# The edge step of a graph kernel in a layout of 32-column units, with linear2 ahead of the second turn and more VectorE operands in PSUM

### What does this kernel compute?

```python
h_s = s @ lin1_ws * a                       # per node, 64
h_v = einsum('nci,cd->ndi', v, lin1_wv) * a # per node, 32 x 3
w = silu(edge_scalars @ fc_w1) @ fc_w2      # per edge, 64 -> 64 -> 224
w1, w2, w3, w4, w5 = split(w, [64, 128, 160, 192])
es, ev = h_s[src], h_v[src]
e0, e1 = edge_attr[:, :1], edge_attr[:, 1:4]
mid_s = concat([w1 * es * e0, w4 * einsum('eci,ei->ec', ev, e1)])
mid_v = concat([(w2 * es)[:, :, None] * e1[:, None, :],
                w3[:, :, None] * ev * e0[:, :, None],
                w5[:, :, None] * cross(ev, e1[:, None, :])])
agg_s, agg_v = segment_sum(mid_s, dst), segment_sum(mid_v, dst)
pre_s = s @ sc_ws * a + agg_s @ lin2_ws * a
pre_v = einsum(v, sc_wv) * a + einsum(agg_v, lin2_wv) * a
y = x + concat([silu(pre_s[:, :64]), sigmoid(pre_s[:, 64:]) * pre_v])
```

### What was edited?

- The messages lie in 14 units of 32 columns in another order, so that each of a tile's four segment-sum products has 160 columns; before, three had 160 and one 192. The sums are 320 columns wide, not 352, written and copied in strided units. The rows of the linear2 weights follow.
- TensorE does linear2 of the step before ahead of the second turn, not behind it.
- VectorE copies the iota once and the edge attributes of each step into unused columns of PSUM, and reads them there. The third silu writes its result over its input in PSUM, and the splits read it there. The buffer `hidden` is gone.
- VectorE's order in a step is attributes, messages, weighings, splits, first add, one-hots (two steps ahead), second add; before, it was messages, first add, one-hots (one step ahead), second add, weighings, splits.
- New waits follow: `weights` waits for VectorE's weighings of its step, `hidden` for the one-hots and splits before it.

```diff
...
+IOTA_AT = PAIRS * P
+EA_AT = WNUM
 TILES = STEPS * STEP_TILES
...
-M_C, M_A, M_FY, M_FZ, M_DX, M_DY, M_B, M_DZ, M_FX, MSG = 0, 96, 160, 192, 224, 256, 288, 352, 384, 416
+U_C, U_A, U_FY, U_DX, U_FZ, U_B, U_DY, U_FX, U_DZ, UNITS = 0, 3, 5, 7, 8, 9, 10, 12, 13, 14
+MSG = NV * UNITS
...
-SUM_X, SUM_GAP, SUM_Z, SUM_0, SUM_Y, SUMS = 0, 160, 192, 0, 160, 352
-TURNED_AT = (0, 224, 96)
-B_ROW = (32, 32, 64)
-CROSS = ((0, 0, 2, -1), (0, 96, 1, 1), (1, 96, 0, -1), (1, 0, 2, 1), (2, 0, 1, -1), (2, 32, 0, 1))
+SUMS = 10 * NV
+TURNED_AT = (0, 6 * NV, 3 * NV)
+B_SLOT = (2, 1, 0)
+CROSS = ((0, 0, 1, -1), (0, 96, 2, -1), (2, 0, 0, 1), (2, 96, 1, 1), (1, 0, 2, 1), (1, 96, 0, -1))
 BANK = 512
...
-        hid=sb("hidden", [P, 2, PAIRS * P]),
...
                 act.activation(b["hid2"][0:64, u, 0, :], ps[0:64, :], ACT.Silu, scale=scale)
-                act.activation(b["hid2"][64:128, u, 1, :], ps[64:128, :], ACT.Silu, scale=scale)
-                act.activation(b["hid"][:, u, :], ps, ACT.Silu, scale=scale).then_inc(b["hid_ok"], 1)
+                act.activation(b["hid2"][64:128, u, 1, :], ps[64:128, :], ACT.Silu, scale=scale)\
+                   .then_inc(b["high_ok"], 1)
+                act.wait_ge(b["high_ok"], step + 1)
+                act.activation(ps, ps, ACT.Silu, scale=scale).then_inc(b["hid_ok"], 1)
...
                     act.wait_ge(b["turn_mm"], 2 * step - 1 + half)
-                act.activation(b["sums"][:, half, :], b["sum_ps"][half][:, 0:SUMS], ACT.Copy)\
+                act.activation(b["sums"][:, half, :].rearrange("p (t k c) -> p t k c", t=2, c=NV),
+                               b["sum_ps"][half][:, 0:SUMS].rearrange("p (k t c) -> p t k c", t=2, c=NV), ACT.Copy)\
                    .then_inc(b["sum_ok"], 1)
...
-            for step in range(AHEAD):
+            hidden(0, 0)
+            weigh(0, 0)
+            for step in range(1, AHEAD):
                 hidden(0, step)
-            weigh(0, 0)
             steps(act, body)
...
         def _(dve):
             def onehots(i, n):
...
                     b["hot"][:, :, :],
-                    k["iota"][:, :].unsqueeze(1).broadcast_to([P, STEP_TILES, SLOTS]),
+                    b["hid_ps"][:, IOTA_AT:IOTA_AT + SLOTS].unsqueeze(1).broadcast_to([P, STEP_TILES, SLOTS]),
                     k["rel"][:, bass.ds(step * STEP_TILES, STEP_TILES)].unsqueeze(2)
...
+            def attributes(n):
+                dve.tensor_copy(b["w_ps"][:, EA_AT:EA_AT + 4 * STEP_TILES],
+                                b["est"][:, n % RING, PAIRS * P:EST_COLS]).then_inc(b["ea_ok"], 1)
             def weigh(i, n, p):
                 step = RING * i + n
-                dve.wait_ge(b["hot_ok"], step + 1)
-                if n >= 2:
-                    dve.wait_ge(b["sum_mm"], 2 * step - 2)
-                ea = b["est"][:, n % RING, PAIRS * P:EST_COLS].rearrange("p (t c) -> p t c", c=4)
+                if p == 0:
+                    dve.wait_ge(b["hot_ok"], step + 1)
+                    dve.wait_ge(b["ea_ok"], step + 1)
+                    if n >= 2:
+                        dve.wait_ge(b["sum_mm"], 2 * step - 2)
+                ea = b["w_ps"][:, EA_AT:EA_AT + 4 * STEP_TILES].rearrange("p (t c) -> p t c", c=4)
                 dve.tensor_tensor(
                     b["s"][:, n % 2, 2 * p:2 * p + 2, :, :],
-                    b["hot"][:, 2 * p:2 * p + 2, :].unsqueeze(2).broadcast_to([P, 2, 4, SLOTS]),
-                    ea[:, 2 * p:2 * p + 2, :].unsqueeze(3).broadcast_to([P, 2, 4, SLOTS]), ALU.mult)\
+                    ea[:, 2 * p:2 * p + 2, :].unsqueeze(3).broadcast_to([P, 2, 4, SLOTS]),
+                    b["hot"][:, 2 * p:2 * p + 2, :].unsqueeze(2).broadcast_to([P, 2, 4, SLOTS]), ALU.mult)\
                     .then_inc(b["s_ok"], 1)
...
                     dve.wait_ge(b["sum_mm"], 2 * step - 2)
-                m = b["msg"][:, n % 2, :, :]
+                m = b["msg"][:, n % 2, :, :].rearrange("p t (u c) -> p t u c", c=NV)
                 w = b["w_ps"][:, :].rearrange("p (t c) -> p t c", t=STEP_TILES)
...
-                def blocks(v, at, count, stride, width):
-                    near = v[:, :, at // stride * stride:at // stride * stride + count * stride]
-                    off = at % stride
-                    return near.rearrange("p t (k c) -> p t k c", k=count)[:, :, :, off:off + width]
-                dve.tensor_tensor(
-                    blocks(m, M_A, 2, M_B - M_A, NS), blocks(w, W_AB, 2, NS, NS),
-                    g[:, :, 0:NS].unsqueeze(2).broadcast_to([P, STEP_TILES, 2, NS]), ALU.mult)
-                for at, of, first, count in ((M_C, W_C, 0, 3), (M_DX, W_D, 0, 2), (M_FY, W_F, 1, 2),
-                                             (M_DZ, W_D, 2, 1), (M_FX, W_F, 0, 1)):
-                    last = dve.tensor_tensor(
-                        blocks(m, at, count, NV, NV),
-                        w[:, :, of:of + NV].unsqueeze(2).broadcast_to([P, STEP_TILES, count, NV]),
-                        blocks(g, NS + NV * first, count, NV, NV), ALU.mult)
-                last.then_inc(b["msg_ok"], 1)
-            def split(i, n):
-                step = RING * i + n
-                dve.wait_ge(b["hid_ok"], step + 1)
+                w1, w2 = (w[:, :, at:at + NS].rearrange("p t (k c) -> p t k c", c=NV) for at in (W_AB, W_AB + NS))
+                es = g[:, :, 0:NS].rearrange("p t (k c) -> p t k c", c=NV)
+                ev = g[:, :, NS:FEAT].rearrange("p t (k c) -> p t k c", c=NV)
+                def vectors(units, of, comps):
+                    count = len(range(UNITS)[units])
+                    return dve.tensor_tensor(
+                        m[:, :, units, :], w[:, :, of:of + NV].unsqueeze(2).broadcast_to([P, STEP_TILES, count, NV]),
+                        ev[:, :, comps, :], ALU.mult)
+                dve.tensor_tensor(m[:, :, U_A:U_A + 2, :], w1, es, ALU.mult)
+                dve.tensor_tensor(m[:, :, U_B:U_B + 3:2, :], w2, es, ALU.mult)
+                vectors(slice(U_C, U_C + 3), W_C, slice(0, 3))
+                vectors(slice(U_DX, UNITS, 3), W_D, slice(0, 3))
+                vectors(slice(U_FY, U_FZ + 1, 3), W_F, slice(1, 3))
+                vectors(slice(U_FX, U_FX + 1), W_F, slice(0, 1)).then_inc(b["msg_ok"], 1)
+            def split(i, n, t):
+                step = RING * i + n
+                if t == 0:
+                    dve.wait_ge(b["hid_ok"], step + 1)
                 u = n % 2
-                for t, first, second in ((0, slice(0, 64), slice(64, 128)), (1, slice(64, 128), slice(0, 64))):
-                    last = dve.tensor_sub(b["hid2"][second, u, t, :], b["hid"][first, u, :],
-                                          b["hid2"][first, u, t, :].bitcast(F32))
-                last.then_inc(b["split_ok"], 1)
+                first, second = ((slice(0, 64), slice(64, 128)), (slice(64, 128), slice(0, 64)))[t]
+                dve.tensor_sub(b["hid2"][second, u, t, :], b["hid_ps"][first, 0:PAIRS * P],
+                               b["hid2"][first, u, t, :].bitcast(F32)).then_inc(b["split_ok"], 1)
...
                 step = RING * i + n
+                if left >= 1:
+                    dve.wait_ge(b["w_mm"], step + 1)
+                    attributes(n + 1)
                 messages(i, n, left)
+                if left >= 1:
+                    weigh(i, n + 1, 0)
+                    weigh(i, n + 1, 1)
                 if n >= 1:
                     at = bases(2 * step - 2, 2)
+                if left >= 2:
+                    split(i, n + 2, 0)
+                    split(i, n + 2, 1)
+                if n >= 1:
                     if n >= 2:
...
                     add(0, at[0])
-                if left >= 1:
-                    onehots(i, n + 1)
+                if left >= 2:
+                    onehots(i, n + 2)
                 if n >= 1:
...
                     add(1, at[1])
-                if left >= 1:
-                    for p in range(PAIRS - 1):
-                        weigh(i, n + 1, p)
-                if left >= 2:
-                    split(i, n + 2)
-            for ps in b["sum_ps"]:
-                dve.memset(ps[0:64, SUM_GAP:SUM_Z], 0.0)
+            dve.tensor_copy(b["hid_ps"][:, IOTA_AT:IOTA_AT + SLOTS], k["iota"][:, :]).then_inc(b["iota_ok"], 1)
             dve.memset(b["out_ps"][0:OUTS, 0:2 * P], 0.0).then_inc(b["zeroed"], 1)
+            dve.wait_ge(b["iota_ok"], 1)
             onehots(0, 0)
             dve.wait_ge(b["est_in"][0], 16)
+            attributes(0)
             for p in range(PAIRS - 1):
                 weigh(0, 0, p)
-            split(0, 0)
-            split(0, 1)
+            for step in range(2):
+                split(0, step, 0)
+                split(0, step, 1)
+            onehots(0, 1)
             dve.wait_ge(b["zeroed"], 1)
...
                 pe.wait_ge(b["est_in"][n % RING], 16 * (i + n // RING + 1))
+                pe.wait_ge(b["hot_ok"], step if n >= 1 else 1)
                 if n >= 1:
```

(33 more changed lines are left out.)

### What does the profiler show before the change?

One profiled execution on the slowest core, in us unless ns is written; L12 is line 12 of the kernel. 1 busy time (PEld: TensorE's weight loads), 2 busy tenths in 40 slices (PEclk: granted clock), 3 DMA queues, 4 the chain that ended last, 5 costly groups with the idle time before them and its releaser, 6 DMA issues. The chain is left out here.

```text
span 2310.4 us, 63895 instructions
## 1 busy us (share of the span) xinstructions
PE 2244.1 (97%) x21698; PEld 1930.0 (84%) x21698; DVE 1812.1 (78%) x3942; ACT 1495.0 (65%) x4190; POOL 1614.6 (70%) x1622
## 2 busy tenths in 40 slices
PE   5979999999999999999999999999999999999997
PEld 4758888888888888888888888888888888888885
DVE  6757788887888887888877888877888877888867
ACT  3856666666666666666666666666666666666655
POOL 0157777777777777777777777777777777777726
PEclk9989999999999999999999999999999999999995
DMA  4533333333333333333333333333333333333319
GB/s 121 169 88 94 88 88 89 88 89 92 89 88 86 86 87 89 86 86 86 86 89 88 86 86 86 87 90 86 87 86 87 87 90 86 87 86 87 87 37 280
DMA packets 156091, 217.30 MB, mean 94 GB/s; under 512 B 32640, under 2 KB 128832, under 8 KB 156048
## 3 DMA queue, kind: packets, MB, share of 16 engines
q0 software_dynamic: 77392, 136.17, 23.7%
q1 hardware_dynamic: 78368, 79.81, 12.7%
q10 hardware_dynamic: 288, 0.85, 0.1%
HBM read 200.65 MB, written 16.06 MB: 94 GB/s over the span
## 5 line engine op out<-in xcount | busy, mean ns | idle before, releaser
L576 POOL DMA_INDIRECT gathered<-h_table,src_sb x1563 | 1556.7, 996 | 528.7 <-issue 417.2
L650 ACT ACTIVATE weighted_onehot<-onehot,edge_stream 128x64 f32<-128x64 f32 x2088 | 527.3, 335 | 280.0 <-DVE onehot L677 280.0
L717 DVE TENSOR_TENSOR messages<-weights_ps,gathered 128x384 f32<-128x384 f32 (+2 forms) x1305 | 574.9, 506 | 0.0
L819 PE MATMUL sums_ps_b<-messages,weighted_onehot 128*64 128x160 f32 (+1 forms) x6264 | 549.9, 308 | 0.0
L819 PE MATMUL sums_ps_a<-messages,weighted_onehot 128*64 128x160 f32 (+1 forms) x6264 | 523.4, 310 | 0.0
L819 PEld LDWEIGHTS sums_ps_b<-messages,weighted_onehot 128*64 128x64 f32 x6264 | 476.0, 136 | 17.6
L735 DVE TENSOR_TENSOR acc<-acc,out_ps 96x128 f32 x524 | 147.0, 281 | 404.1 <-PE out_ps L857 403.7
L819 PEld LDWEIGHTS sums_ps_a<-messages,weighted_onehot 128*64 128x64 f32 x6264 | 432.5, 137 | 29.7 <-issue 0.2
L800 PE MATMUL weights_ps<-fc,hidden_parts 128*128 128x224 f32 x3132 | 414.5, 282 | 3.4 <-DVE messages L717 3.4
L800 PEld LDWEIGHTS weights_ps<-fc,hidden_parts 128*128 128x128 f32 x3132 | 372.9, 193 | 4.2 <-issue 4.2
L837 PEld LDWEIGHTS turned_ps<-ident,sums 128*128 128x128 f32 x1566 | 161.9, 141 | 237.7 <-ACT sums L630 165.1
(11 more groups left out here) (95 smaller groups left out, 1364.4 us busy)
## 6 DMA issues: line engine op xcount, KB each, us to landing
edge_stream<-in_edge_stream SPq DMA_DIRECT2D x261, 204.0 KB
gathered<-h_table,src_sb POOLq DMA_INDIRECT x1563
xin<-in_x SPq DMA_DIRECT2D x24, 320.0 KB, 3.5
h_table<-rows POOLq DMA_DIRECT2D x24, 320.0 KB, 4.4
x_again<-in_x SPq DMA_DIRECT2D x24, 320.0 KB, 4.6
y<-out_rows SPq DMA_DIRECT2D x24, 320.0 KB, 3.9
dst_i<-in_dst SPq DMA_DIRECT2D x1, 783.0 KB, 6.4
src_sb<-in_src ACTq DMA_DIRECT2D x1, 783.0 KB, 6.6
```

The lines of the kernel that those rows point to most:

```text
L576: pool.indirect_dma_start(b["rows"][:, slot, t, :], None, table[:, :], bass.IndirectOffsetOnAxis(ap=of, axis=0)).then_inc(b["rows_in"][slo ...
L650: last = act.activation(b["s"][:, n % 2, t, c, :], b["hot"][:, t, :], ACT.Copy, scale=b["est"][:, n % RING, at:at + 1])
L717: last = dve.tensor_tensor(blocks(m, at, count, NV, NV), w[:, :, of:of + NV].unsqueeze(2).broadcast_to([P, STEP_TILES, count, NV]), blocks ...
L819: last = pe.matmul(out, lhs, rhs, start=start, stop=stop, skip_group_check=True)
```

### How fast was the old version?

| | us |
|---|---|
| median of three runs | 2315.76 |
| the profiled execution | 2312.56, span 2310.4 |
| TensorE busy | 2244.1 (97% of the span) |
| VectorE busy | 1812.1 (78%) |
| ScalarE busy | 1495.0 (65%) |
| GpSimd busy | 1614.6 (70%) |
| granted TensorE clock, 150 to 2200 us | 1.00 of full speed |
| one copy of the turned sums on ScalarE, mean | 0.489 |
| one silu on ScalarE, mean | 0.484 to 0.491 |
| VectorE's six message products of a step, first start to last end (1201.44 to 1204.51 us) | 3.07 |
| one gather on GpSimd, and the issue time before it | 0.95 and 0.30 |

### What was expected?

TensorE paced the kernel at 8.11 us a step; alone it would then need 7.52 us, but a new loop across engines holds steps to 7.84 us, 0.27 us less, 70 us over 261 steps: 2246 us, range 2180 to 2290 us.

### Faster or slower?

The edit saved 2.8% of the run time.

The changed kernel takes 2249.98 us (median of four runs, 2248.86 to 2250.84) against 2315.64 us for the kernel before: a ratio of 0.9718, with an interval of 0.9706 to 0.973, or 66 us less. The profiled execution has a span of 2248.5 us.

A forecast was written before the change was run, and what follows sets the result against it.

The forecast's parts named there:

- TensorE paces the kernel before: TensorE's step of 8.11 us, 261 times, is nearly the whole time; VectorE, ScalarE and GpSimd have idle time in each.
- 160 columns save 0.32 us a step: Segment sums on TensorE: 160 columns for 168 on average save about 0.16 us a window, 0.32 us a step.
- Linear2 ahead of the turn saves 0.27 us: On TensorE, linear2 fills the pause before the second turn: 0.69 us of load wait, 0.27 us counted as a gap.
- TensorE's own pace: TensorE alone, after both savings, would need about 7.52 us a step, and the kernel 2162 us.
- The loop: Second turn through ScalarE and VectorE to TensorE's weights two steps on: 7.16 + 8.5 = 15.7 us, 7.84 us a step.
- Operands in PSUM: VectorE's operands in PSUM hardly change its durations; they relieve GpSimd, not the limit, whose six gathers need about 7.5 us.
- The way to a slower kernel: Splits or silu fall behind ScalarE's weighing, adding over 1 us: step 8.3 us, kernel near 2360 us; chance of slower 0.08.

### Why was the prediction right in its time and wrong in one step?

The kernel was forecast at 2246 us, with TensorE's savings half eaten by a new loop across engines; it took 2249.98 us. The main cause of the measured outcome is the narrower segment sums, less what the new loop of waits took back. With the narrower sums alone the kernel took 2231.6 us, 83 us less than before. With linear2 ahead of the second turn as well it took 2171.9 us, 60 us less again. The rest of the change (VectorE's new order, its operands in PSUM and the waits that come with them) then costs 78 us, and 2250 us are left.

- **TensorE paces the kernel before: right.** Narrower sums and linear2 ahead of the turn shorten TensorE's work and its pause, and the kernel became shorter by just that; VectorE, ScalarE and GpSimd followed. GpSimd waited for the messages in 162 of some 186 steps before, so it had time left:

```profile
POOL gathered L576 <- DVE messages L717: 90.3, 162, 0.6
```

- **160 columns save 0.32 us a step: right in size, but its working gives half of that.** The forecast took 70 ns for a record of 168 columns on average and put the saving at 0.16 us a window. In proportion to the columns, 160 for 168, 1.69 us becomes 1.61, which is 0.08 us a window and 0.16 us a step. The measured saving is the larger one: from the first window's sums to the first turn it was 3.73 us (1.69 and 2.04 us) and is 3.41 us with the narrower sums alone, and the step fell from 8.05 to 7.74 us. It would fit if the products into the upper 64 partitions (352 columns a tile before, 320 now) and those into the lower 64 (320 both times) run side by side, so that only the longer half counts: 32 of 352 columns of 3.73 us are 0.34 us, an estimate. No run here tests that.
- **Linear2 ahead of the turn saves 0.27 us: a little high.** In the old order it saved 60 us, or 0.23 us a step. TensorE's own pace was put at 7.52 us a step and 2162 us, and measured at 7.51 us and 2171.9 us; the forecast took its 0.59 us from a step of 8.11 us, one of the long ones, while the mean step before is 8.05 us.
- **The loop: right, and shown.** The forecast was that the second turn, its copy, ScalarE's weighing, the one-hots, the messages and VectorE's weighing come to 8.5 us, that they start 7.16 us into a step, and that they so hold two steps to 15.7 us, 7.84 us each. In the two steps of the timeline it was 7.25 us and then 8.26 us, 15.5 us in all; turn and copy, put at 1.15 us, took 0.91 us. The weights waited in every second step, and a step took 7.79 us on average. With ScalarE's weighing moved ahead of its copy, so that the one-hots no longer wait for the turn, the kernel took 2191.0 us. With linear2 behind the turn again, which gives TensorE its pause back but shortens the loop, it took 2244.7 us. Thus the two edits to the order cancel each other: the place of linear2 earns 60 us in the old order and nothing in the new one. There is some luck in the 4 us between forecast and result: the step before (8.11 for 8.05 us) and the step after (7.84 for 7.79 us) were both put about 0.05 us too long, and the time was worked out from their difference.
- **Operands in PSUM: half right.** VectorE's durations hardly moved, as forecast: the weighing 689 to 677 ns, the one-hots 559 to 557, the splits 553 to 556. The step that failed is that they only relieve GpSimd, which isn't the limit, as six gathers need about 7.5 us. In the kernel before, a gather took 996 ns on average, so six with their issue times took 7.8 us, and 7.5 us holds only where no gather is stretched. In the new order that decides: with both operands in SBUF the changed kernel took 2281.3 us, 31 us more, a gather took 1015 ns and not 945, and the messages waited for rows. The forecast put these operands at nothing, and its time came out all the same because the changed kernel has them. They don't pay for the new order, though, since the old one runs at 2171.9 us with both operands in SBUF.
- **The way to a slower kernel** (splits or silu behind ScalarE's weighing, 8.3 us a step) didn't come about: the splits stood ahead of the one-hots' wait in every step read.

What stays open: of the 78 us the moved weighing gives back 59. The other 19 us lie nearly all in the steps, 7.57 us on average against 7.51 us. In every second one the weights still start 0.11 us after VectorE's weighing has ended. The timeline there reads as a shorter loop of the same kind, which starts at the product of the hidden layer and not at the second turn: from that product over its three silus, ScalarE's weighing, the one-hots, the messages and VectorE's weighing to the weights it is 9.79 us (1206.62 to 1216.41 us). No run takes that loop apart. Nor does any show why both operands in SBUF stretch one gather of six to 1.4 us or more in one order of the work and none in the other.

### What carries over to other kernels?

Count a loop of waits over as many steps as it spans, and add up its durations before moving work: a wait that reaches two steps ahead sets half of its length as the least step, even where each engine has idle time. Time the parts of a change one by one; here the new order of work on the other engines, with the waits that it needs, cost 78 of the 143 us that the narrower sums and linear2's place had brought. When a busy engine's order changes, look again at the engines that ran with little slack, since a stretch of their work that was hidden before may come to set the step.

### What did the runs show of the hardware?

A gather issued by GpSimd takes 0.94 or 0.95 us in all these kernels unless one is stretched, and in the kernels whose timelines were read a stretch (1.22 and 1.30 us before, 1.11 with the layout alone, up to 1.62 in the changed kernel with SBUF operands) fell beside VectorE's weighings or splits with two operands in SBUF. With one of them in PSUM there was no stretch in the steps read, and the mean was 945 ns. The Trainium skill, "SBUF — State Buffer", section "SBUF: two separate sides", says that VectorE and GpSimd share a pair of ports as an exclusive lock, held for a whole instruction, and names a VectorE instruction with two SBUF inputs as one that takes it, against a GpSimd instruction that reads SBUF. The traces with stretched gathers agree with that rule. But two SBUF operands don't stretch a gather by themselves: with the layout and linear2's place alone, gathers ran beside such instructions too, and the mean of all was 946 ns. There gathers and steps kept the same distance, 7.50 us; which moment of a gather has to meet which instruction wasn't tried.

TensorE's shorter sums don't show where one looks first. The second window's sums start 1.69 us after the first's before the change (1207.22 to 1208.91 us) and 1.68 us after, though a product of 192 columns went; what fell is the time from the second window's start to the turn, from 2.04 to 1.73 us (1200.80 to 1202.84 before, 1206.18 to 1207.91 after). So the starts of matmuls in a run of them didn't show here what each costs; the distance to the next kind of work did.
